# First attention of a six-layer decoder kernel: values stationary in four column groups, sums by a product with ones, context transposed

## The chip, the cores and the metric

The kernel runs on the 8 cores of one Trainium2 chip. Sixteen sequences of 128 tokens are split evenly, two to a core, and no core talks to another. The metric is the device time of one launch, in microseconds (us), of the slowest core. Lower is better.

## What is computed

Six layers follow each other on x (128 tokens of width 256 per sequence), each fed by a layer norm and added to x: causal self-attention, cross-attention over three levels of a context, a mixture of experts, gated linear attention, a masked cross-attention and a ternary linear layer. The change touches the first one only:

```python
q = (x @ Wq).reshape(b, s, h, hd).transpose(0, 2, 1, 3)      # h = 16 heads, hd = 16
...
scores = jnp.einsum('bhqd,bhkd->bhqk', q, k) * a_k
causal = jnp.triu(jnp.ones((s, s), dtype=bool), k=1)
scores = jnp.where(causal, -jnp.inf, scores)
attn = jax.nn.softmax(scores / np.sqrt(hd), axis=-1)
ctx = jnp.einsum('bhqk,bhkd->bhqd', attn, v)
ctx = ctx.transpose(0, 2, 1, 3).reshape(b, s, h * hd)
...
x = x + _L0_attn_ref(_layernorm(x, axis=-1), L0_attn_Wq, L0_attn_Wk, L0_attn_Wv, L0_attn_Wo, L0_attn_bo, L0_attn_rel_emb)
```

The softmax's exponentials are taken first, and the division by their sum comes after the product with the values.

## The kernel before

The program gives each engine a queue written out by hand: one block of code for SP (which issues the DMAs), POOL (GpSimd), ACT (ScalarE), PE (TensorE) and DVE (VectorE), in which the steps are called in the order in which the engine executes them, and semaphores tie the queues together. A step that waits holds up all that stands behind it on its engine. `t` is the sequence (0 or 1), `g` a group of four heads of the first attention, `c` a half of the 256 features (eight heads).

For each sequence the first attention does this. `a_q` and `a_kv` project queries, keys and values. `a_scores(t, g)` puts the scores of four heads into PSUM bank `g`: a causal mask (L914) and the products (L925 for sequence 0, L920 for sequence 1). DVE's `a_lowest(t, g)` scales them by the relative position and takes the row maxima (L1425), and negates these (L1429). ACT's `a_exp(t, g)` takes the exponentials (L568), one instruction per head. PE's `a_turn(t, g)` transposes the four heads' probabilities back into bank `g` (L932), and ACT's `a_pTs(t, g)` copies them to `pT` in SBUF (L575). Then `a_av(t, g)` multiplies them with the values (L945): for each head the transposed probabilities (128 keys by 128 queries) are the stationary operand and the head's 16 value columns, with a column of ones behind them (`VW` = 17), are the moving one. So PSUM, bank `own(t)`, holds per query and head 16 values of the context and the sum of the exponentials. `a_norm(t)` on DVE takes the reciprocals of the 16 sums (L1435) and multiplies the context by them (L1437). The output projection needs the context with the features on the partitions: `a_ctx_T(t)` on PE transposes it in two blocks (L952), ACT's `a_ctxT(t)` copies it to `cxT` (L579), and `a_out(t)` multiplies it with the output weights (L876, which is the line of every projection). DVE's `a_add(t)` adds the result to x (L1443). On it hangs the layer norm of the second attention: statistics (L1393) on DVE, a power on POOL (L392), the application on DVE (L1402), two transposes on PE (`ln_T`, L888), a copy on ACT (L538), and the query projection `x_q`.

PE fills its waits with work of the second attention that needs only the context: `x_k` and `x_v` (projections of the context, L876; `x_v` needs the bank of the second sequence's values, so it waits for ACT's copy `a_vals(1)`), and `x_v_low` (means of the values, L986). The second attention begins while the first is still under way: `x_scores` (L1019), whose scores DVE reduces in `x_max` (L1490, L1491); `x_negate` (L1507) writes the bias of ACT's exponential `x_exp` (L603); `x_turn` (L1038) and `x_av` (L1056) follow.

The lines of the first value product and the normalisation:

```python
m = pe.matmul(PS[:, own(t), h * VW:(h + 1) * VW], pT[:, g, (h % 4) * P:(h % 4 + 1) * P],
              va[:, t, h, :], start=True, stop=True)
...
o = PS[:, own(t), 0:H0 * VW].rearrange("p (h d) -> p h d", h=H0)
dv.reciprocal(o_inv[:, t].unsqueeze(2), o[:, :, HD:VW]).then_inc(S["a_inv"], 1)
```

The other products of the program are of full width, but for a few of the fourth layer, among them one with 32 stationary columns (`g_gk1`, L876 with the tile `l_gk`) and those of L1272 with 32 to 128.

## Time and profile before

| what | value |
|---|---|
| device time, median of 3 runs | 187.41 us (187.26 to 187.63) |
| span of the profiled execution, slowest core (core 0) | 186.2 us |
| spans of the 8 cores in it | 183.1 to 186.2 us |
| PE, matmuls | 166.1 us busy, 89% of the span, 1146 instructions |
| PE, weight loads | 145.5 us, 78% |
| DVE | 128.1 us, 69%, 367 instructions |
| ACT | 100.8 us, 54%, 265 instructions |
| POOL | 89.9 us, 48%, 116 instructions |

The profiled execution's own time is that of the table's second row: the profile gives it as the span from the first to the last instruction of the slowest core, and the runs' device time is 1.2 us above it. Busy shares are of the whole span; PE's ends of matmuls are modelled. An f32 product shows as two passes in the rows, each with its weight load, so four products are "x8"; f32 transposes show as one pass each. The chain of waits follows the work that ended last back through what released it. The granted clock is PE's, as a share of 2.4 GHz.

### The profile page before, as it was taken

Reading aid. Unit: us, or ns where it says so; the run is one execution under the profiler, and the core shown is the slowest. Engines: PE = TensorE matmul, PEld = TensorE weight load, DVE = VectorE, ACT = ScalarE, POOL = GpSimd, SP = SyncE. Lnnn points to the kernel's source line nnn. Section 1 sums busy time; section 2 is a strip of 40 time slices with the busy share of each in tenths; the row PEclk is TensorE's granted clock in tenths of the full one; section 3 lists DMA queues with packets and bytes.
Section 4 is the critical chain, followed back from the end, with each engine's and each line's share of the span. In section 5 each row is a group of like instructions: output and inputs, shape, how many; then the busy total and the mean of one; then the engine's idle time right before and its main releaser. Section 6 shows DMA issues by size and latency. Waiting matters only on the chain.

```text
span 186.2 us, 3436 instructions; the slowest of 8 cores (183.1 to 186.2 us)
## 1 busy us (share of the span) xinstructions
PE 166.1 (89%) x1146; PEld 145.5 (78%) x1146; DVE 128.1 (69%) x367; ACT 100.8 (54%) x265; POOL 89.9 (48%) x116
## 2 busy tenths in 40 slices
PE   7766999989899999988799797999998799999664
PEld 7656988768668799967799696999996696799632
DVE  4416583595886965474986799999988269558462
ACT  0301686447377987734776663877743276520520
POOL 1200696050356383293288898799932404023423
PEclk9997899996999999999999999999999999999999
DMA  5999999997000005810000000000000000000001
GB/s 150 208 304 308 334 341 362 312 320 253 33 0 0 4 4 158 250 60 0 0 2 4 0 0 0 4 0 2 5 0 0 4 0 0 0 4 0 0 2 56
DMA packets 4097, 16.20 MB, mean 87 GB/s; under 512 B 976, under 2 KB 1392, under 8 KB 3056
## 3 DMA queue, kind: packets, MB, share of 16 engines
q1 hardware_dynamic: 4080, 15.99, 27.5%
q8 instruction: 9, 0.15, 0.3%
q14 instruction: 8, 0.07, 0.1%
HBM read 15.72 MB, written 0.26 MB: 86 GB/s over the span
## 4 chain that ended last, share of the span: by engine, by line
PE 59%; DVE 15%; POOL 9%; DMA 6%; issue 5%; ACT 2%; SPq 1%; DVEq 0%; POOLq 0%; ACTq 0%
PE PS L876 15%; PE PS L1180 10%; DMA on_chip_const<-const 6%; PE PS L1195 6%; PE PS L1056 6%; POOL on_chip_halves L452 4%; PE PS L1019 3%; PE PS L1038 3%; DVE on_chip_xn L1402 3%; POOL on_chip_halves L458 2%; PE PS L932 2%; PE PS L925 2%; PE PS L945 2%; POOL on_chip_ln_rs L392 2%; PE PS L1272 2%
## 5 line engine op out<-in xcount | busy, mean ns | idle before, releaser
L1180 PE MATMUL PS<-on_chip_halves 128*128 128x256 f32 x258 | 34.5, 284 | 0.9 <-POOL on_chip_halves L452 0.8
L1180 PEld LDWEIGHTS PS<-on_chip_halves 128*128 128x128 f32 x258 | 32.3, 191 | 1.5 <-POOL on_chip_halves L452 1.5
L452 POOL TENSOR_TENSOR on_chip_halves<-on_chip_e_gu,on_chip_halves 128x512 fp32r<-128x512 f32 x16 | 21.5, 1342 | 3.4 <-ACT on_chip_halves L645 3.4
L1195 PE MATMUL PS<-on_chip_halves 128*128 128x256 f32 (+1 forms) x132 | 19.6, 286 | 3.8 <-DVE on_chip_halves L1704 2.5
L1195 PEld LDWEIGHTS PS<-on_chip_halves 128*128 128x128 f32 (+1 forms) x132 | 17.2, 191 | 4.5 <-issue 3.0
L392 POOL TENSOR_TENSOR on_chip_ln_rs<-on_chip_ln_varsb,on_chip_mhalf 128x1 f32<-128x1 f32 x12 | 6.9, 578 | 27.7 <-DVE on_chip_ln_varsb L1397 27.6
L1704 DVE TENSOR_TENSOR on_chip_halves<-on_chip_work,on_chip_halves 128x256 fp32r<-128x256 f32 (+1 forms) x22 | 15.6, 710 | 1.9 <-ACT on_chip_halves L754 1.9
L1718 DVE SCALAR_TENSOR_TENSOR on_chip_X<-PS,on_chip_comb_sb,on_chip_X 128x256 f32<-128x256 f32 x34 | 14.8, 475 | 0.3 <-PE PS L1195 0.3
L754 ACT ACTIVATE on_chip_halves<-on_chip_work 128x256 fp32r<-128x256 f32 (+1 forms) x22 | 9.1, 412 | 10.7 <-DVE on_chip_work L1699 10.7
L458 POOL TENSOR_TENSOR on_chip_halves<-on_chip_e_dn,on_chip_halves 128x256 fp32r<-128x256 f32 x16 | 14.6, 914 | 0.0
L568 ACT ACTIVATE on_chip_work<-on_chip_work,on_chip_low 128x128 f32<-128x128 f32 x32 | 10.2, 390 | 7.5 <-DVE on_chip_low L1429 7.5
L538 ACT ACTIVATE on_chip_xnT<-PS 128x256 f32<-128x256 f32 x12 | 4.6, 384 | 16.8 <-PE PS L888 16.2
L452 POOL TENSOR_TENSOR on_chip_halves<-on_chip_s_gu,on_chip_halves 128x512 fp32r<-128x512 f32 (+1 forms) x6 | 7.1, 1194 | 12.1 <-ACT on_chip_halves L645 12.1
L1699 DVE TENSOR_TENSOR on_chip_work<-PS,on_chip_work 128x256 f32<-128x256 f32 (+1 forms) x22 | 9.3, 421 | 2.4 <-ACT on_chip_work L747 1.8
L414 POOL TENSOR_TENSOR on_chip_work<-on_chip_kT,on_chip_const 128x1024 f32<-128x1024 f32 x2 | 3.8, 1898 | 14.3 <-ACT on_chip_kT L542 14.3
L888 PE MATMUL PS<-on_chip_const,on_chip_xn 128*128 128x128 f32 x24 | 5.2, 297 | 6.1 <-DVE on_chip_xn L1402 5.0
L1425 DVE CUSTOM_DVE_ANT_0 on_chip_work<-PS,on_chip_nA 128x128 f32<-128x128 f32 x32 | 7.3, 285 | 3.8 <-PE PS L925 3.2
L1402 DVE TENSOR_SCALAR on_chip_xn<-on_chip_X,on_chip_ln_mv,on_chip_ln_rs 128x256 f32<-128x256 f32 x10 | 7.8, 783 | 3.1 <-POOL on_chip_ln_rs L392 3.0
L445 POOL TENSOR_TENSOR on_chip_work<-on_chip_work,on_chip_mx 128x256 f32<-128x256 f32 (+1 forms) x16 | 7.9, 512 | 4.1 <-DVE on_chip_mx L1497 4.1
L645 ACT ACTIVATE on_chip_halves<-on_chip_e_gu 128x512 fp32r<-128x512 f32 x16 | 9.8, 616 | 0.0
L621 ACT ACTIVATE on_chip_work<-PS 128x512 f32<-128x512 f32 (+1 forms) x16 | 8.8, 561 | 1.7 <-PE PS L1038 1.6
L1490 DVE TENSOR_REDUCE on_chip_work<-PS 128x256 f32<-128x512 f32 x8 | 5.5, 687 | 6.0 <-PE PS L1019 6.0
(204 smaller groups left out, 416.7 us busy)
## 6 DMA issues: line engine op xcount, KB each, us to landing
on_chip_e_gu<-e_gu SPq DMA_DIRECT2D x4, 1024.0 KB, 24.9
on_chip_e_dn<-e_dn SPq DMA_DIRECT2D x4, 512.0 KB, 27.3
on_chip_s_gu<-s_gu SPq DMA_DIRECT2D x1, 1408.0 KB, 17.5
on_chip_aw<-aw SPq DMA_DIRECT2D x2, 512.0 KB, 7.0
on_chip_xw<-xw SPq DMA_DIRECT2D x1, 1024.0 KB, 13.5
on_chip_mw<-mw SPq DMA_DIRECT2D x1, 1024.0 KB, 15.1
on_chip_late<-l_vg SPq DMA_DIRECT2D x1, 1024.0 KB, 7.7
on_chip_s_dn<-s_dn SPq DMA_DIRECT2D x1, 768.0 KB, 20.6
```

The costliest lines, as they stand in the source:

```text
L392: gp.tensor_tensor(ln_rs[:, i:i + 1], ln_var[:, i:i + 1], mhalf[:, 0:1], ALU.pow)\
L452: gp.tensor_tensor(half_of(wgu_low[b % NW], b), gate_up_of(b), half_of(wgu_high[b % NW].bitcast(F32), b), ALU.subtract).then_inc(S["w_low" ...
L458: gp.tensor_tensor(wdn_low[0:n, b % NDN], down_of(b), wdn_high.bitcast(F32)[0:n, b % NDN], ALU.subtract)\
L568: k = act.activation(sc[:, t, h, :], sc[:, t, h, :], ACT.Exp, bias=low[:, t, h:h + 1], scale=1.0)
L645: act.activation(half_of(wgu_high[b % NW], b), gate_up_of(b), ACT.Copy).then_inc(S["w_high"], 1)
L876: m = pe.matmul(ps, lhsT(c), rhs(c), start=(c == 0), stop=(c == chunks - 1))
L1056: k = pe.matmul(PS[:, bank, o:o + VW * max(1, 2 * level)], pT2[:, m % 4, i * P:(i + 1) * P], values, start=True, stop=True)
L1180: m = pe.matmul(ps, half_of(w[b % NW], b)[:, g, c, :], x[:, c, :, :].rearrange("p t k -> p (t k)"), start=(i == 0), stop=(i == len(steps) ...
L1195: m = pe.matmul(ps, h[0:n, b % NW, t * P:(t + 1) * P], w[0:n, b % NDN], start=(i == 0 and b in (0, *range(NS, NB))), stop=(i == len(halves ...
L1402: dv.tensor_scalar(xn[:, t], X[:, t], ln_mv[:, i, 0:1], ln_rs[:, i:i + 1], ALU.subtract, ALU.mult)\
L1704: dv.tensor_tensor(hh_low[0:n, b % NW, :], hh[0:n, b % NH, :], hh_high.bitcast(F32)[0:n, b % NW, :], ALU.subtract).then_inc(S["hh_low"], 1)
L1718: k = dv.scalar_tensor_tensor(out=X[:, t], in0=ps, scalar=comb[:, t, w:w + 1], in1=X[:, t], op0=ALU.mult, op1=ALU.add)
```

## The change

The operands of the value product change places. The values of a head become stationary and the transposed probabilities move. A head's 16 value columns alone would fill an eighth of the array, so two heads share a block of 32 stationary columns: `va` now has 32 columns per head, the even head's values in the first 16 and the odd head's in the last 16, with zeros in the rest, and the two products are accumulated on the same 32 partitions of PSUM. Four such pairs stand in the four groups of 32 partitions, so one call `a_av(t, c)` covers eight heads, and its output is the context of feature half `c` already transposed. The sums come from the same kind of product, with a block of ones (`a_ones`) in the values' place, and each sum appears on all 16 partitions of its head. A call has 16 products in place of 4 per group of four heads: `summed` outermost, then `half`, then the group `r`, so that consecutive products go to different groups. `a_norm` takes the reciprocal of 128x256 sums and multiplies 128x256 elements straight into `cxT`. PE's `a_ctx_T` and ACT's `a_ctxT` go. POOL clears the whole of `va` and writes the ones.

```diff
@@ -166,9 +166,8 @@
 
         nA = sb("nA", [P, P])
         kT = sb("kT", [P, T, DC, P])
-        va = sb("va", [P, T, H0, VW])
+        va = sb("va", [P, T, H0, 2 * HD])
         top, low = sb("top", [P, T, H0]), sb("low", [P, T, H0])
-        o_inv = sb("o_inv", [P, T, H0])
         cx = sb("cx", [P, T, D])
         cxT = sb("cxT", [P, T, DC, P])
         kx = sb("kx", [P, DC, T, P])
@@ -195,6 +194,7 @@
         m_hide = sb("m_hide_sb", [P, T, P])
         m_low = sb("m_low_sb", [P, T])
         m_nbq = sb("m_nbq_sb", [P, DC, P])
+        a_ones = m_nbq[:, 0, 0:4 * HD].rearrange("p (a b) -> p a b", a=2)
         m_sum = sb("m_sum", [P, T])
         m_inv = sb("m_inv_sb", [P, T])
 
@@ -402,11 +402,15 @@
 
             gp.memset(xq[:, 0, 0, :], 0.0).then_inc(S["filled"], 1)
             gp.memset(mhalf[:, :], -0.5).then_inc(S["filled"], 1)
-            gp.memset(va[:, :, :, HD:VW], 1.0).then_inc(S["filled"], 1)
+            gp.memset(va[:, :, :, :], 0.0).then_inc(S["filled"], 1)
             gp.memset(vx[:, :, :, HD:VW], 0.75).then_inc(S["filled"], 1)
+            gp.memset(a_ones[:, :, :], 0.0).then_inc(S["filled"], 1)
             gp.wait_ge(S["filled"], 2)
             for t in range(T):
                 ln(L_A, t)
+            gp.wait_ge(S["filled"], 5)
+            for half in range(2):
+                gp.memset(a_ones[:, half, half * HD:(half + 1) * HD], 1.0).then_inc(S["filled"], 1)
 
             def a_keys_by_head(c):
                 gp.wait_ge(S["ld_const"], DMA)
@@ -554,7 +558,8 @@
             def a_vals(t):
                 act.wait_ge(S["a_kv_ps"], t + 1)
                 act.wait_ge(S["filled"], 3)
-                act.activation(va[:, t, :, 0:HD], PS[:, 4 + t, D:2 * D].rearrange("p (h d) -> p h d", h=H0),
+                act.activation(va[:, t].rearrange("p (a b) (c d) -> p a (b c) d", b=2, d=HD)[:, :, 0::3, :],
+                               PS[:, 4 + t, D:2 * D].rearrange("p (a b d) -> p a b d", b=2, d=HD),
                                ACT.Copy).then_inc(S["a_v"], 1)
 
             def x_sig():
@@ -571,12 +576,8 @@
             def a_pTs(t, g):
                 act.wait_ge(S["a_pT_ps"], t * 4 + g + 1)
                 if t:
-                    act.wait_ge(S["a_o_ps"], (t - 1) * 4 + g + 1)
+                    act.wait_ge(S["a_o_ps"], g // 2 + 1)
                 act.activation(pT[:, g, :], PS[:, g, :], ACT.Copy).then_inc(S["a_pT"], 1)
-
-            def a_ctxT(t):
-                act.wait_ge(S["a_cT_ps"], t + 1)
-                act.activation(cxT[:, t], two(PS[:, own(t), 0:D]), ACT.Copy).then_inc(S["a_cT"], 1)
 
             def x_k():
                 act.wait_ge(S["x_k_ps"], 1)
@@ -677,7 +678,6 @@
             a_pTs(0,3)
             a_exp(1,0)
             a_vals(1)
-            a_ctxT(0)
             a_exp(1,1)
             a_pTs(1,0)
             a_exp(1,2)
@@ -688,7 +688,6 @@
             a_pTs(1,2)
             a_pTs(1,3)
             x_exp_low(0,0)
-            a_ctxT(1)
             x_exp(0,0)
             x_exp_low(0,1)
             x_pTs(0,0,0)
@@ -932,25 +931,24 @@
                     m = pe.transpose(PS[:, g, (h % 4) * P:(h % 4 + 1) * P], sc[:, t, h, :], ident)
                 m.then_inc(S["a_pT_ps"], 1)
 
-            def a_av(t, g):
-                if g == 0:
+            def a_av(t, c):
+                if c == 0:
                     pe.wait_ge(S["a_v"], t + 1)
+                    pe.wait_ge(S["filled"], 7)
 
                     if t:
                         pe.wait_ge(S["a_qT"], 1)
                     else:
                         pe.wait_ge(S["a_qh"], DC)
-                pe.wait_ge(S["a_pT"], t * 4 + g + 1)
-                for h in range(4 * g, 4 * g + 4):
-                    m = pe.matmul(PS[:, own(t), h * VW:(h + 1) * VW], pT[:, g, (h % 4) * P:(h % 4 + 1) * P],
-                                  va[:, t, h, :], start=True, stop=True)
+                pe.wait_ge(S["a_pT"], t * 4 + 2 * c + 2)
+                for summed in range(2):
+                    for half in range(2):
+                        for r in range(P // (2 * HD)):
+                            h = HC * c + 2 * r + half
+                            m = pe.matmul(PS[r * 2 * HD:(r + 1) * 2 * HD, own(t), summed * D + c * P:summed * D + (c + 1) * P],
+                                          a_ones[:, half, :] if summed else va[:, t, h, :],
+                                          pT[:, h // 4, (h % 4) * P:(h % 4 + 1) * P], start=(half == 0), stop=(half == 1))
                 m.then_inc(S["a_o_ps"], 1)
-
-            def a_ctx_T(t):
-                pe.wait_ge(S["a_ctx"], t + 1)
-                for c in range(DC):
-                    m = pe.transpose(PS[:, own(t), c * P:(c + 1) * P], cx[:, t, c * P:(c + 1) * P], ident)
-                m.then_inc(S["a_cT_ps"], 1)
 
             def a_out(t):
                 pe.wait_ge(S["a_cT"], t + 1)
@@ -1085,33 +1083,27 @@
             x_k()
             a_scores(0,3)
             a_turn(0,1)
+            a_turn(0,2)
             a_av(0,0)
-            a_turn(0,2)
             a_scores(1,0)
+            a_turn(0,3)
+            a_scores(1,1)
             a_av(0,1)
-            a_turn(0,3)
-            a_av(0,2)
-            a_scores(1,1)
-            a_av(0,3)
             x_v()
-            a_ctx_T(0)
             a_scores(1,2)
             a_turn(1,0)
             a_out(0)
             x_v_low()
             a_scores(1,3)
             a_turn(1,1)
+            ln_T(L_X,0)
             a_av(1,0)
-            ln_T(L_X,0)
-            a_av(1,1)
             x_q(0)
             a_turn(1,2)
             a_turn(1,3)
             x_scores(0,0)
-            a_av(1,2)
-            a_av(1,3)
+            a_av(1,1)
             x_scores(0,1)
-            a_ctx_T(1)
             a_out(1)
             x_turn(0,0,0)
             x_scores(0,2)
@@ -1430,12 +1422,11 @@
                     .then_inc(S["a_low"], 1)
 
             def a_norm(t):
-                dv.wait_ge(S["a_o_ps"], (t + 1) * 4)
-                o = PS[:, own(t), 0:H0 * VW].rearrange("p (h d) -> p h d", h=H0)
-                dv.reciprocal(o_inv[:, t].unsqueeze(2), o[:, :, HD:VW]).then_inc(S["a_inv"], 1)
+                dv.wait_ge(S["a_o_ps"], (t + 1) * DC)
+                dv.reciprocal(cx[:, t], PS[:, own(t), D:2 * D]).then_inc(S["a_inv"], 1)
                 dv.wait_ge(S["a_inv"], t + 1)
-                dv.tensor_tensor(cx[:, t].rearrange("p (h d) -> p h d", h=H0), o[:, :, 0:HD],
-                                 over(o_inv[:, t], 2, HD), ALU.mult).then_inc(S["a_ctx"], 1)
+                dv.tensor_tensor(cxT[:, t].rearrange("p c q -> p (c q)"), PS[:, own(t), 0:D], cx[:, t], ALU.mult)\
+                    .then_inc(S["a_cT"], 1)
 
             def a_add(t):
                 dv.wait_ge(S["a_out_ps"], t + 1)
```

The order of PE's queue moves with it. In the first sequence, from the turn of heads 4 to 7 (L932 before, L931 now) to the value projection `x_v` (L876, L875), it was before:

```order
L932 MATMUL PS<-on_chip_const,on_chip_work 128x128 x4
L945 MATMUL PS<-on_chip_va,on_chip_work 128x17 x4
L932 MATMUL PS<-on_chip_const,on_chip_work 128x128 x4
L914 MATMUL PS<-on_chip_mask_r 128x512
L920 MATMUL PS<-on_chip_work,on_chip_qT 128x512
L945 MATMUL PS<-on_chip_va,on_chip_work 128x17 x4
L932 MATMUL PS<-on_chip_const,on_chip_work 128x128 x4
L945 MATMUL PS<-on_chip_va,on_chip_work 128x17 x4
L914 MATMUL PS<-on_chip_mask_r 128x512
L920 MATMUL PS<-on_chip_work,on_chip_qT 128x512
L945 MATMUL PS<-on_chip_va,on_chip_work 128x17 x4
L876 MATMUL PS<-on_chip_xw,on_chip_ctxT 128x256 x4
```

and is now:

```order
L931 MATMUL PS<-on_chip_const,on_chip_work 128x128 x8
L948 MATMUL PS<-on_chip_work,on_chip_va 32x128 x8
L948 MATMUL PS<-on_chip_work,on_chip_m_nbq_sb 32x128 x8
L913 MATMUL PS<-on_chip_mask_r 128x512
L919 MATMUL PS<-on_chip_work,on_chip_qT 128x512
L931 MATMUL PS<-on_chip_const,on_chip_work 128x128 x4
L913 MATMUL PS<-on_chip_mask_r 128x512
L919 MATMUL PS<-on_chip_work,on_chip_qT 128x512
L948 MATMUL PS<-on_chip_work,on_chip_va 32x128 x8
L948 MATMUL PS<-on_chip_work,on_chip_m_nbq_sb 32x128 x8
L875 MATMUL PS<-on_chip_xw,on_chip_ctxT 128x256 x4
L913 MATMUL PS<-on_chip_mask_r 128x512
```

The turn of heads 8 to 11 has moved ahead of the first value products (the two turns now read x8), which need it no more than before but stand behind it. Each call L948 (eight products with `va`, eight with the ones in `m_nbq_sb`) covers what two rows L945 did, and the second call comes after both score blocks of sequence 1.

In the second sequence, from the turn of heads 4 to 7 to the context's transposes and the output projection, it was before:

```order
L932 MATMUL PS<-on_chip_const,on_chip_work 128x128 x4
L945 MATMUL PS<-on_chip_va,on_chip_work 128x17 x4
L888 MATMUL PS<-on_chip_const,on_chip_xn 128x128 x2
L945 MATMUL PS<-on_chip_va,on_chip_work 128x17 x4
L876 MATMUL PS<-on_chip_xnT,on_chip_xw 128x128 x4
L932 MATMUL PS<-on_chip_const,on_chip_work 128x128 x8
L1019 MATMUL PS<-on_chip_late,on_chip_xq 128x512
L945 MATMUL PS<-on_chip_va,on_chip_work 128x17 x8
L1019 MATMUL PS<-on_chip_late,on_chip_xq 128x512
L952 MATMUL PS<-on_chip_const,on_chip_cx 128x128 x2
```

and is now:

```order
L931 MATMUL PS<-on_chip_const,on_chip_work 128x128 x4
L887 MATMUL PS<-on_chip_const,on_chip_xn 128x128 x2
L948 MATMUL PS<-on_chip_work,on_chip_va 32x128 x8
L948 MATMUL PS<-on_chip_work,on_chip_m_nbq_sb 32x128 x8
L875 MATMUL PS<-on_chip_xnT,on_chip_xw 128x128 x4
L931 MATMUL PS<-on_chip_const,on_chip_work 128x128 x8
L1017 MATMUL PS<-on_chip_late,on_chip_xq 128x512
L948 MATMUL PS<-on_chip_work,on_chip_va 32x128 x8
L948 MATMUL PS<-on_chip_work,on_chip_m_nbq_sb 32x128 x8
L1017 MATMUL PS<-on_chip_late,on_chip_xq 128x512
L875 MATMUL PS<-on_chip_aw,on_chip_cxT 128x256 x2
```

The layer norm's transposes (L888, L887) have moved ahead of all value products of this sequence; the first call stands whole between them and the query projection (L876, L875 with `xw`), and the second call, as before, between the two first scores of the second attention (L1019, L1017). The context's transposes (L952) are gone. On DVE the order of the queue is unchanged; there the reciprocal reads 128x256 in place of 128x16.

## Rows read from the trace of the kernel before

**Rows 1.** The page: the clock granted to PE, in 40 slices of the span.
```profile
PEclk9997899996999999999999999999999999999999
```

**Rows 2.** Chain of waits of core 0, 31 to 44 us: start, us, what.
```profile
31.44 0.80 PE PS L945 x8
...
35.80 0.88 PE PS L876 x4
...
39.62 1.94 DVE on_chip_xn L1402
```

**Rows 3.** Timeline of PE, core 0: start, us busy, engine, line, operation.
```profile
25.22 0.96 PE L945 MATMUL PS<-on_chip_va,on_chip_work 128*128 128x17 f32 x8
...
32.08 1.97 PE L876 MATMUL PS<-on_chip_xw,on_chip_ctxT 128*128 128x256 f32 x8
33.89 0.38 PE L952 MATMUL PS<-on_chip_const,on_chip_cx 128*128 128x128 f32 x2
34.03 0.48 PE L914 MATMUL PS<-on_chip_mask_r 128*128 128x512 f32 x1
...
35.20 0.60 PE L932 MATMUL PS<-on_chip_const,on_chip_work 128*128 128x128 f32 x4
...
41.88 0.96 PE L945 MATMUL PS<-on_chip_va,on_chip_work 128*128 128x17 f32 x8
42.69 1.33 PE L876 MATMUL PS<-on_chip_xnT,on_chip_xw 128*128 128x128 f32 x8
...
47.07 1.86 PE L945 MATMUL PS<-on_chip_va,on_chip_work 128*128 128x17 f32 x16
48.78 1.10 PE L1019 MATMUL PS<-on_chip_late,on_chip_xq 128*128 128x512 f32 x2
```

**Rows 4.** Timeline of ACT, core 0.
```profile
24.83 1.28 ACT L568 ACTIVATE on_chip_work<-on_chip_work,on_chip_low 128x128 f32<-128x128 f32 x4
...
26.28 0.58 ACT L575 ACTIVATE on_chip_work<-PS 128x512 f32<-128x512 f32 x1
```

**Rows 5.** Timeline of DVE, core 0.
```profile
32.27 0.26 DVE L1435 RECIPROCAL on_chip_o_inv<-PS 128x16 f32<-128x16 f32 x1 [3.08 <-PE PS L945]
...
49.00 0.25 DVE L1435 RECIPROCAL on_chip_o_inv<-PS 128x16 f32<-128x16 f32 x1
...
49.62 0.35 DVE L1507 TENSOR_SCALAR on_chip_x_bias_sb<-on_chip_mx 128x4 f32<-128x4 f32 x1
```

**Rows 6.** Weight loads by form: busy us, mean ns of one, idle before.
```profile
L876 PEld LDWEIGHTS PS<-on_chip_xnT,on_chip_l_gk 128*32 128x32 f32 x8 | 0.7, 109 | 0.3 <-issue 0.2
L1272 PEld LDWEIGHTS PS<-on_chip_work 128*64 128x64 f32 x8 | 0.6, 136 | 0.2
```

**Rows 7.** Timeline of PE at 145 us: a product with 32 stationary columns.
```profile
145.75 0.62 PE L876 MATMUL PS<-on_chip_xnT,on_chip_l_gk 128*32 128x128 f32 x4
146.31 2.05 PE L876 MATMUL PS<-on_chip_xnT,on_chip_late 128*128 128x128 f32 x16
```

**Rows 8.** DVE groups by form: reciprocals, and a multiply out of PSUM.
```profile
L1515 DVE RECIPROCAL on_chip_o_inv<-PS 128x24 f32<-128x24 f32 x4 | 1.2, 305 | 4.2 <-PE PS L1056 4.2
...
L1437 DVE TENSOR_TENSOR on_chip_cx<-PS,on_chip_o_inv 128x256 f32<-128x256 f32 x2 | 0.8, 424 | 0.1
...
L1435 DVE RECIPROCAL on_chip_o_inv<-PS 128x16 f32<-128x16 f32 x2 | 0.5, 254 | 3.1 <-PE PS L945 3.1
...
L1843 DVE RECIPROCAL on_chip_m_inv_sb<-on_chip_m_sum 128x1 f32<-128x1 f32 x2 | 0.3, 158 | 0.6 <-ACT on_chip_work L831 0.6
```

**Rows 9.** Window 43.49 to 46.90 us of core 0: busy by engine, PEclk, DMA share, GB/s.
```profile
43.49:46.90 3.41, 3.41 (x13) 2.71 (x13) 1.03 (x4) 2.24 (x6) 0.00 (x0) 0.50 0.57 211
```

**Rows 10.** Timeline of DVE, core 3.
```profile
38.84 1.92 DVE L1402 TENSOR_SCALAR on_chip_xn<-on_chip_X,on_chip_ln_mv,on_chip_ln_rs 128x256 f32<-128x256 f32 x1
...
46.79 0.25 DVE L1435 RECIPROCAL on_chip_o_inv<-PS 128x16 f32<-128x16 f32 x1
```

**Rows 11.** Timeline of POOL, core 0, at the start.
```profile
4.80 1.22 POOL L392 TENSOR_TENSOR on_chip_ln_rs<-on_chip_ln_varsb,on_chip_mhalf 128x1 f32<-128x1 f32 x2 [3.67 <-DVE on_chip_ln_varsb L1397]
```

2 lines of the change are left out of this document (1 added, 1 removed).

## The prediction

> **What bounds the kernel now.** The page shows the matrix engine, PE, busy for most of the span, so I read the stretch of the first attention (about 15 to 52 us) in the chain of waits and then in the timelines of PE, ACT and DVE. In the chain the value products (L945) are links of 0.80 us each, the output projection is one of 0.88 us, and the longest link that is not PE's is the DVE instruction that applies the second layer norm, issued at 39.62 us [rows 2]. From 25 to 40 us PE has nearly always something to do, so work added to its queue is paid in full there. From 47 us on, the normalisation of the second sequence (reciprocal at 49.00 us) stands in DVE's queue directly ahead of the bias of the second attention's first exponential, 49.62 us [rows 5]: what is added there is paid too. I read nothing after 57 us as changed: the queues behind it are the same, and I let it move as a whole. The clock granted to PE falls in two places on this core, one of them inside the stretch: 0.50 from 43.49 to 46.90 us, which is the lower of its two levels (1.2 of 2.4 GHz), after it had stood about a microsecond waiting for that layer norm [rows 1, 9].
>
> **The change, part by part.** Sums are made against the profiled execution, span 186.2 us. The median of the runs, 187.41 us, is 1.2 us above that span, and I add the difference of the sum to the median. About 0.2% (0.4 us) is what a measurement of this kernel can tell from nothing.
>
> *One call of value products.* The old unit is four heads: four products, two passes of PE each (f32), 0.80 us, or 0.10 per pass; a pass moves only 17 columns but loads 128 stationary ones [rows 2]. The new unit is eight heads: 16 products, each again two passes, now with 32 stationary and 128 moving columns. A pass of 128 moving columns takes 0.11 us (four passes of 256 columns: 0.88) [rows 2]. The trace has a product with 32 stationary and 128 moving columns too: four passes from 145.75 to 146.31 us, 0.56 us, so 0.44 of passes and 0.12 for going into this form and out of it [rows 7]. All of them write the same 32 partitions, so no row shows whether products to different column groups run beside each other. In the program two passes of one product follow each other on one group, and the next product goes to the next group. If groups overlap and passes begin in program order, the second pass of a product waits for its first, and the first pass of the next product runs beside it: one product per 0.11 us, plus up to 0.027 us for its weights (a load of 64 columns takes 136 ns, one of 32 takes 109 [rows 6]). So a call takes 16 x 0.11 + 0.12 = 1.88 us at least and 16 x 0.137 + 0.12 = 2.31 at most; I take 2.10, the middle. The bounds beyond that are no overlap, 32 x 0.11 + 0.12 = 3.64, and all four groups at the pace of the loads, 32 x 0.027 + 0.12 = 0.98. I take the two-fold overlap since it follows from the order of the passes.
> A rule speaks for more: by the Trainium skill, "TensorEngine Tiling (Array Packing)", section "Theoretical Speedup", a stationary side of up to 32 columns gives up to 4x. By that rule the call takes what the second bound gives, which is the first rival.
>
> *Four terms on the path.* (1) First sequence. Old: from 25.22 us to the value projection at 32.08 [rows 3]. New: the turn of heads 8 to 11 now stands ahead of the value products and must wait for their exponential, which ends at 24.83 + 1.28 = 26.11; the products then wait for the copy that ends at 26.28 + 0.58 = 26.86 [rows 4], so they start at 26.93. Behind them come two score blocks of 1.17 us (34.03 to 35.20 [rows 3]), one turn of 0.44 (four passes) and two calls: 26.93 + 2.34 + 0.44 + 4.20 = 33.91, against 32.08: +1.83. The two transposes of the context that followed are gone, -0.14 (33.89 to 34.03 [rows 3]). Together +1.7. (2) Second sequence: between the transpose of the layer norm and the query projection stood one old unit, 41.88 to 42.69, 0.81 us [rows 3], under which ScalarE's copy was hidden. Now the whole first call stands there: 2.10 - 0.81 = +1.3. (3) Behind the first scores of the second attention one call replaces two units, 47.07 to 48.78 [rows 3]: 2.10 - 1.71 = +0.4. (4) The reciprocal. It read 16 sums per partition in 254 ns, 24 in 305, and one in 158 [rows 8]: 6.4 ns per element between 16 and 24 and again between 1 and 16. Now it reads 256: 254 + 240 x 6.4 = 1790 ns, +1.54 us each time. For the first sequence it is hidden: it starts at about 34.1 us and the multiply (424 ns [rows 8]) is done at 36.4, while PE's value projection, scores and turn run until 37.3. If that cover went, up to 1.54 us would be added. For the second it lies ahead of the bias of the first exponential [rows 5]: +1.5.
> By the Trainium skill, "VectorE: DVE Perf Modes", section "Walkthrough: the 8-slice pipeline in each mode", a reciprocal iterates with a repeat count of 8 at 0.96 GHz, 8.3 ns per element, an estimate of 2.29 us; the sum would be 0.5 higher. The rows here say 6.4.
>
> *Terms at nothing.* ScalarE's two context copies (L579) go; the first lay under PE's scores, the second under DVE's work, and both are already inside the waits counted above. The bigger memsets on POOL come before its first power, for which it idles 3.67 us at the start [rows 11]. The copy of the values keeps its 256 elements. The late DVE writes into the tile that lends its space to the ones come some 100 us afterwards.
>
> Sum: 1.7 + 1.3 + 0.4 + 1.5 = **+4.9 us**, so **192.3 us**. With calls of 1.88 and 2.31 us, which count four times, it is +4.0 and +5.8. What the clock does is the other unknown: from the layer norm's instruction to the second reciprocal core 0 took 49.00 - 39.62 = 9.38 us with the lower clock in it, core 3 46.79 - 38.84 = 7.95 without [rows 2, 5, 10], so 1.4 us hang on one such stretch. The change makes PE's wait for the layer norm longer (the old unit that filled 0.8 us of it moves behind it), so I expect the slowest core to keep its stretch. This likeliest case by itself is 191.0 to 194.3.
>
> **Rivals.**
> *All four groups run at once.* A call is 0.98 us. Then (1) is bound by ScalarE: the value projection waits for the copy that stands behind the exponential of the first new scores, and (1) comes to about 0; (2) is +0.2, (3) adds nothing since DVE gets there later, (4) stays +1.5. Sum +1.7, 189.1 us. For it speaks that the products address four groups in turn; against it that each has two passes in a row on one group.
> *No overlap.* A call is 3.64 us: (1) is +4.8, (2) +2.8, (3) +1.9, (4) +1.5, sum +11.0, 198.4 us. For it: no row shows two products at once. Against it: every product has its own quarter of the array and of the partitions.
> *Faster: the array stays busy and the clock holds.* Place: the slowest core from 40 to 48 us. Price: -1.4 us, the stretch at the lower clock [rows 9], if wider moving sides keep the clock up where 17 columns did not. It decides only if the rest costs less than 1.4: calls of about 1 us, and a reciprocal that goes at the pace of the multiply, 0.42 us, so that (4) is 0.2. Then 0 + 0.2 + 0.2 - 1.4 = -1.0, 186.4 us. Against it: the three reciprocals lie on one line.
>
> **How the numbers follow.** Likeliest case 0.63; four groups 0.18; no overlap 0.14; faster 0.05, of which I give 0.01 to a cancellation within 0.2%, and 0.01 more of the four-group case. The range goes from 188.8, just below the four-group case, to 194.6, above the likeliest one's upper end; left out are no overlap and faster, 0.19. Faster by over 0.2%: 0.04. Within 0.2%: 0.02. Slower: 0.94.
>
> **What would show it.** In the changed kernel's profile: calls of L948 that start 0.11 to 0.14 us apart per product (0.03 per pass means four groups, 0.22 per product none); a reciprocal L1426 of 1.8 us; the value projection at 33.9 us on a core whose first scores start at 15.5; the query projection 3.0 later than before, the second reciprocal 3.4 later, the bias behind it 4.9 later; everything after it shifted alike. A reciprocal near 0.4 us, or a call near 1 us, would make the prediction wrong in size, both together in sign; so would half-clock stretches on all cores or on none.

## The result, and the profile after

The changed kernel takes 189.58 us (median of 4 runs, 189.10 to 190.91); the kernel before, run beside it, 187.52 us (187.26 to 188.61). The ratio is 1.013, 95% interval 1.0088 to 1.0172: about 2.1 us slower, where 4.9 were forecast. The direction is right and the time lies in the range. But the likeliest case (191.0 to 194.3) did not happen: what happened is the first rival, all four groups at once, which had been worked out to 189.1. The prediction itself names a call near 1 us as the sign that it is wrong in size; the time lies in the range only because the range was drawn down to take in that rival.

The page of the changed kernel, slowest core (core 3): span and busy time, granted clock in 40 slices.
```profile
span 187.6 us, 3559 instructions; the slowest of 8 cores (186.0 to 187.6 us)
...
PE 163.2 (87%) x1206; PEld 141.2 (75%) x1206; DVE 131.8 (70%) x367; ACT 100.1 (53%) x263; POOL 90.9 (48%) x119
...
PEclk9858999999969999999999999999999999999999
```
PE has 60 more instructions than before and is 2.9 us less busy; DVE is 3.7 us busier. The dip of the clock that stood at the tenth digit before [rows 1] now stands at the twelfth (51.6 to 56.3 us).

The chain of waits of core 3: start, us, what.
```profile
27.55 1.08 PE PS L948 x32
...
32.90 0.28 ACT on_chip_va L561
...
33.31 1.96 PE PS L875 x8
...
40.63 1.93 DVE on_chip_xn L1394
...
43.04 1.01 PE PS L948 x32
...
48.83 1.67 DVE on_chip_cx L1426
50.52 0.42 DVE on_chip_cxT L1428
50.95 0.09 DVE on_chip_x_bias_sb L1498
51.06 1.15 ACT on_chip_work L604 x4
```
A call of 32 passes is a link of 1.0 us. The reciprocal L1426 is a link that the chain did not have, directly ahead of the bias L1498, as forecast.

The timeline of PE on the same core shows the call by itself, and the waits that the change made or lengthened (in brackets: idle time, and what ended it).
```profile
26.70 0.66 PE L931 MATMUL PS<-on_chip_const,on_chip_work 128*128 128x128 f32 x4 [1.88 <-ACT on_chip_work L573]
27.55 0.64 PE L948 MATMUL PS<-on_chip_work,on_chip_va 128*32 128x128 f32 x16 [0.18 <-ACT on_chip_work L580]
27.98 0.65 PE L948 MATMUL PS<-on_chip_work,on_chip_m_nbq_sb 128*32 128x128 f32 x16
28.55 0.50 PE L913 MATMUL PS<-on_chip_mask_r 128*128 128x512 f32 x1
...
33.31 1.96 PE L875 MATMUL PS<-on_chip_xw,on_chip_ctxT 128*128 128x256 f32 x8 [0.86 <-ACT on_chip_va L561]
...
51.00 1.13 PE L875 MATMUL PS<-on_chip_aw,on_chip_cxT 128*128 128x256 f32 x4 [1.95 <-DVE on_chip_cxT L1428]
52.26 0.86 PE L1036 MATMUL PS<-on_chip_const,on_chip_work 128*128 128x128 f32 x4
52.91 1.92 PE L1017 MATMUL PS<-on_chip_late,on_chip_xq 128*128 128x512 f32 x2
```
The first call starts at 27.55 us and the next work at 28.55: 1.00 us. One at a time, 32 passes of 0.11 us would be 3.5 us. The single records of this call show how it comes about: the first passes of four different products start at 27.545, 27.551, 27.558 and 27.565 us, and behind each of them come seven more passes of the same group, about 0.11 us apart. So each group works through its own eight passes (8 x 0.11 = 0.9 us) beside the other three. The last row is a block of scores that takes 1.0 us at the full clock; here it took 1.92, in the dip.

The timeline of DVE, core 3, answers to [rows 5, 8]:
```profile
32.51 1.76 DVE L1426 RECIPROCAL on_chip_cx<-PS 128x256 f32<-128x256 f32 x1 [0.93 <-PE PS L948]
...
48.75 1.75 DVE L1426 RECIPROCAL on_chip_cx<-PS 128x256 f32<-128x256 f32 x1
50.52 0.42 DVE L1428 TENSOR_TENSOR on_chip_cxT<-PS,on_chip_cx 128x256 f32<-128x256 f32 x1
50.87 0.16 DVE L1498 TENSOR_SCALAR on_chip_x_bias_sb<-on_chip_mx 128x4 f32<-128x4 f32 x1
```

**A common ruler.** Cores start their first scores at different times (14.1 to 16.5 us in these two kernels), so in all that follows times are counted from a core's first score instruction, L913 (L914 before), to four points: the first and the second addition of a_add, the first bias of x_negate, and the fifth x_max, the first of the second sequence (its second instruction). On cores without a half-clock stretch on the way, the kernel before has 20.66, 34.37, 32.16 and 43.56 us; the changed one 21.13, 36.15, 34.29 and, with a stretch of half clock that begins at 51 to 53 us, 46.2. The mean over all eight cores of the absolute time of the fifth x_max is 59.65 us before and 61.78 after: +2.1 us, which is what the runs show as a whole. So all of the loss has arisen by then. Some executions are slower, with a lower clock on one die, whatever the kernel: the ratios leave them out, and as the profiled execution of e0_after is one of them, no conclusion below hangs on its count of stretches.

The windows of the changed kernel from 50.5 to 54.5 us, for PE: length, busy, PEclk, DMA share, GB/s; core 2 and core 6.
```profile
50.50:54.50 4.00, 3.88 (x15) 0.57 0.00 0
...
50.50:54.50 4.00, 3.35 (x23) 1.00 0.00 0
```
Core 2 does 15 passes in 4 us at a mean clock of 0.57, core 6 does 23 at 1.00. Five of eight cores (2, 3, 4, 5, 7) have such a stretch here, at 1.2 instead of 2.4 GHz; before, none had.

### The profile page after: what moved, and what is told of

It is laid out like the page before. It is cut to its first block, busy times and chain, and to the rows that moved or that the text cites. A ratio compares the mean times of both kernels' runs of the same rounds, so it can differ in the third digit from the quotient of the medians.

```text
span 187.6 us, 3559 instructions; the slowest of 8 cores (186.0 to 187.6 us)
## 1 busy us (share of the span) xinstructions
PE 163.2 (87%) x1206; PEld 141.2 (75%) x1206; DVE 131.8 (70%) x367; ACT 100.1 (53%) x263; POOL 90.9 (48%) x119
## 3 DMA queue, kind: packets, MB, share of 16 engines
q1 hardware_dynamic: 4080, 15.99, 26.7%
## 4 chain that ended last, share of the span: by engine, by line
PE 58%; DVE 17%; POOL 8%; ACT 6%; issue 5%; DMA 4%; SPq 0%; DVEq 0%; ACTq 0%; POOLq 0%
PE PS L875 17%; PE PS L1172 10%; PE PS L1054 6%; PE PS L1187 6%; DMA on_chip_aw<-aw 4%; PE PS L1017 4%; PE PS L1036 4%; POOL on_chip_halves L456 4%; DVE on_chip_xn L1394 2%; POOL on_chip_halves L462 2%; ACT on_chip_work L573 2%; PE PS L1264 2%; POOL on_chip_ln_rs L392 2%; DVE on_chip_work L1417 1%; DVE on_chip_low L1421 1%
## 5 line engine op out<-in xcount | busy, mean ns | idle before, releaser
L887 PE MATMUL PS<-on_chip_const,on_chip_xn 128*128 128x128 f32 x24 | 5.1, 295 | 6.8 <-DVE on_chip_xn L1394 5.7
L1054 PEld LDWEIGHTS PS<-on_chip_vx,on_chip_work 128*128 128x128 f32 x64 | 9.0, 200 | 1.0 <-issue 1.0
## 6 DMA issues: line engine op xcount, KB each, us to landing
on_chip_mw<-mw SPq DMA_DIRECT2D x1, 1024.0 KB, 14.1
```

The source lines that it names most:

```text
L1054: k = pe.matmul(PS[:, bank, o:o + VW * max(1, 2 * level)], pT2[:, m % 4, i * P:(i + 1) * P], values, start=True, stop=True)
```

## The experiments

Ratios are to the kernel before, run on the same chip; the runs were made in four groups, each on a chip of its own (e1, e2, e3, e5; e0, e6, e7, e8; e4, e9, e10; e11). Idle is PE's wait right ahead of the second output projection (in e8 there are two, before and behind the context's transposes). The last column counts the cores (of 8) that have a half-clock stretch that begins at 24 to 30, 41 to 45, and 50 to 54 us.

| kernel | ratio (95%) | idle | bias | 2nd a_add | 5th x_max | half clock |
|---|---|---|---|---|---|---|
| before | 1 | 0.47 | 32.16 | 34.37 | 43.56 | 0, 2, 0 |
| after | 1.013 (1.0088 to 1.0172) | 1.95 | 34.29 | 36.15 | 46.18 | 2, 1, 5 |
| e0_after | 1.0081 (1.0046 to 1.0116) | 1.96 | 34.29 | 36.15 | 46.19 | 2, 1, 7 |
| e1_short_recip | 1.0016 (0.9974 to 1.0057) | 0.45 | 32.79 | 34.84 | 44.01 | 2, 0, 0 |
| e2_one_group | 1.0311 (1.0224 to 1.0398) | 1.25 | 38.18 | 40.04 | 49.21 | 0, 0, 0 |
| e3_warm | 1.0069 (1.0019 to 1.0118) | 0 | 34.29 | 36.15 | 45.33 | 2, 0, 0 |
| e4_act_inverse | 1.0015 (0.9974 to 1.0055) | 0.35 | 32.69 | 34.54 | 43.72 | 0, 0, 0 |
| e5_vals_early | 1.0104 (1.0062 to 1.0146) | 1.96 | 33.38 | 35.23 | 44.41 | 2, 0, 4 |
| e6_split | 1.0046 (1.0012 to 1.0080) | 1.16 | 33.49 | 35.34 | 44.52 | 4, 1, 0 |
| e7_split_vals | 1.0013 (0.9977 to 1.0048) | 1.15 | 32.66 | 34.52 | 43.69 | 1, 1, 0 |
| e8_before_long | 1.012 (1.0072 to 1.0168) | 1.39 + 0.47 | 34.38 | 36.60 | 46.98 | 0, 2, 7 |
| e9_halves | 1.0004 (0.9967 to 1.0041) | 0.91 | 32.46 | 34.31 | 43.49 | 3, 2, 0 |
| e10_before_vals | 1.0026 (0.9989 to 1.0063) | 0.47 | 32.23 | 34.45 | 43.64 | 0, 6, 0 |
| e11_all | none | 0.35 | 31.92 | 33.77 | 42.95 | 3, 0, 0 |

The three points are of one core without a stretch between its first scores and them, except the fifth x_max of after, e0 and e8, which have the one at 50 to 54 us. A stretch that ends before the first scores can still leave 0.1 us: so it is in the rows of e7 and e10.

**e0_after**: the changed kernel, unedited, beside the second group.

> The changed kernel as it is, beside the others of this group. Theory: ratio to the kernel before 1.008 to 1.017, the second a_add 36.2 us after the first scores on a core without a half-clock stretch before it (before: 34.4). Rival (chip alone decides): ratio under 1.003.

1.0081; this interval overlaps that of the first measurement, and all three points return within 0.02 us. The change costs about 1%: 0.8% here, 1.3% in the first measurement.

**e1_short_recip.** Leaves out: only 16 of the 256 sums of each partition are inverted, and the multiply repeats those.
```diff
-dv.reciprocal(cx[:, t], PS[:, own(t), D:2 * D])
+dv.reciprocal(cx[:, t, 0:H0], PS[:, own(t), D:D + H0])
```

> Leaves out part of the computation: of the 256 sums per partition only the first 16 are inverted, so the reciprocal reads 128x16 as in the kernel before, and the multiply spreads these 16. Everything else is as in the changed kernel (189.58 us). Theory A (the 128x256 reciprocal of the second sequence, 1.75 us, stands ahead of the second attention's first bias, so 1.5 us of the loss are its): the second reciprocal takes 0.25 us, the bias comes 1.5 us earlier relative to that reciprocal's start, PE's wait ahead of the output projection shrinks from 1.95 us to about 0.5, and the time falls by 1.3 to 1.9 us, to 187.7 to 188.3. Theory B (the reciprocal is hidden and the loss comes from PE going into and out of the narrow form and from the waits of the first sequence): the time stays within 0.4 us of 189.6.

The bias comes at 32.79 instead of 34.29: 1.50 us earlier, which is 1.75 less the 0.25 of a reciprocal of 16 elements, all of it. PE's wait at the output projection falls from 1.95 to 0.45:
```profile
48.50 1.13 PE L875 MATMUL PS<-on_chip_aw,on_chip_cxT 128*128 128x256 f32 x4 [0.45 <-DVE on_chip_cxT L1428]
```
What is left of the change at the bias, 32.79 - 32.16 = 0.63 us, is the cost of the calls and of their order. In time the ratio is 1.0016, on 187.52 us 187.8, as theory A had it.

**e2_one_group.** The same 32 passes of a call, with the column group as the outermost loop.
```diff
-for summed in range(2):
-    for half in range(2):
-        for r in range(P // (2 * HD)):
+for r in range(P // (2 * HD)):
+    for summed in range(2):
+        for half in range(2):
```

> The same products, but the loop over the column group is outermost: the eight passes of one group of 32 columns follow each other before the next group's begin. Theory A (passes begin in the order of the program; the four-fold overlap of the changed kernel needs consecutive products on different groups): 32 passes of 0.11 us, a call of 3.5 us in place of 1.0, no two passes of a call start within 0.05 us except at a change of group, and the time is 6 to 10 us longer, 196 to 200 us. Theory B (each group has a queue of its own and PE takes passes ahead out of order): calls stay near 1.0 to 1.3 us and the time within 1 us of 189.6.

A call now takes 2.4 us instead of 1.0; theory A had 3.5, and 6 to 10 us on the changed kernel where 3.4 were found. The timeline of PE, the last call (begun at 48.25, core 3), at its first change of group and at its end:
```profile
48.25 0.62 PE L948 MATMUL PS<-on_chip_work,on_chip_va 128*32 128x128 f32 x4
48.71 0.27 PE L948 MATMUL PS<-on_chip_work,on_chip_m_nbq_sb 128*32 128x128 f32 x1
48.72 0.30 PE L948 MATMUL PS<-on_chip_work,on_chip_va 128*32 128x128 f32 x1
48.82 0.27 PE L948 MATMUL PS<-on_chip_work,on_chip_m_nbq_sb 128*32 128x128 f32 x1
48.85 0.27 PE L948 MATMUL PS<-on_chip_work,on_chip_va 128*32 128x128 f32 x1
48.93 0.27 PE L948 MATMUL PS<-on_chip_work,on_chip_m_nbq_sb 128*32 128x128 f32 x1
48.96 0.27 PE L948 MATMUL PS<-on_chip_work,on_chip_va 128*32 128x128 f32 x1
49.04 0.27 PE L948 MATMUL PS<-on_chip_work,on_chip_m_nbq_sb 128*32 128x128 f32 x1
...
49.97 0.27 PE L948 MATMUL PS<-on_chip_work,on_chip_m_nbq_sb 128*32 128x128 f32 x1
50.00 0.27 PE L948 MATMUL PS<-on_chip_work,on_chip_va 128*32 128x128 f32 x1
50.11 0.60 PE L948 MATMUL PS<-on_chip_work,on_chip_m_nbq_sb 128*32 128x128 f32 x4
50.64 0.70 PE L1017 MATMUL PS<-on_chip_late,on_chip_xq 128*128 128x512 f32 x1
```
Passes of one group go 0.11 us apart. A group has four passes with `va` and then four with the ones; the next group's first pass (48.72) starts right behind this group's fifth (48.71), and its last three (48.82, 48.93, 49.04) come after that, though the program has them first. So passes to different groups do not begin in the order of the program, which is the premise of theory A; and they do not all run freely either, as theory B had it. A new group starts every 0.47 us, beside the second half of the one ahead, and the call takes 2.39 us. What lets three passes of a group stand back while the next group begins, and no more, the trace does not show. Nothing but the order differs from the changed kernel, so it is the turn through the four groups that makes the call short. The second a_add comes 3.9 us later (40.04 against 36.15). The run is also a test of the rest of the forecast's sum, against the kernel before. With 2.39 us in the place of 2.10, term (1) is +2.3 and the chip shows 22.97 - 20.66 = 2.31 at the first a_add; terms (1) to (4) are +6.1 and the bias moved by 38.18 - 32.16 = 6.02. In time it is 1.0311, on 187.5 us +5.8 (interval 4.2 to 7.5).

**e3_warm.** Ten products without a use fill PE's wait for cxT.
```diff
 x_scores(0,1)
+keep_warm(10,3)
 a_out(1)
```

> Adds ten products with the identity into a free bank, 20 passes of about 0.11 us, where PE waits for the context of the second sequence (1.95 us ahead of the output projection). Theory A (the half-clock stretch that begins between 51 and 53 us on five of eight cores follows from this wait and costs the slowest cores about a microsecond): no core shows a stretch there, and the slowest core gets 0.5 to 1.2 us faster even though the projection may start 0.2 us later, so 188.4 to 189.1. Theory B (the stretch costs nothing since DVE and ACT set the pace there): the stretch goes and the time stays within 0.4 us of 189.6, or is up to 0.3 longer.

Bias and a_add stay where they were (34.29, 36.15), so the filling takes nothing from DVE's path; no core has the stretch at 50 to 54 us any more, and the fifth x_max is at 45.33 instead of 46.18 to 46.27. The stretch costs 0.9 us on these cores; over the five cores of the changed kernel that have one it is 0.5 to 0.9. PE's timeline, core 1:
```profile
47.27 2.40 PE L882 MATMUL PS<-on_chip_const 128*128 128x128 f32 x20
49.50 1.03 PE L875 MATMUL PS<-on_chip_aw,on_chip_cxT 128*128 128x256 f32 x4
...
51.13 1.02 PE L1017 MATMUL PS<-on_chip_late,on_chip_xq 128*128 128x512 f32 x2
```
In time it is 1.0069, not to be told from e0's 1.0081, so the 0.5 to 1.2 us that theory A gave the slowest core are not seen there.

**e4_act_inverse.** ScalarE forms the inverse as exp(-ln(sum)); DVE only multiplies.
```diff
+act.activation(cx[:, t], PS[:, own(t), D:2 * D], ACT.Ln)
+act.activation(cx[:, t], cx[:, t], ACT.Exp, scale=-1.0)
-dv.reciprocal(cx[:, t], PS[:, own(t), D:2 * D])
```

> The reciprocal is taken from DVE: ScalarE forms it as exp(-ln(sum)), two instructions of 128x256 (0.36 us each by the copies L556 and L561), for the first sequence behind its copy of the values, for the second ahead of L614. Theory A (the 1.75 us in DVE's queue are what delays the bias): the bias of the first exponential comes 1.3 to 1.5 us earlier than in the changed kernel, PE's wait at the output projection falls from 1.95 us to about 0.9, no half-clock stretch at 51 to 53 us; ratio to the kernel before 0.998 to 1.003. Rival: changing the function on ScalarE costs more than an instruction each time, the exponentials behind it come later, and the time is not under the changed kernel's (1.008).

Theory A, with more gained than it said. The bias is 1.6 us earlier than in the changed kernel (1.3 to 1.5 forecast), PE's wait is 0.35 us (0.9 forecast), no core has a half-clock stretch at any of the three places, and the ratio is 1.0015. It is more than the difference between 1.75 and 0.8 us because ScalarE starts as soon as the sums are there, while DVE has the score maxima ahead of its reciprocal. ACT's and PE's timelines, core 5:
```profile
47.13 0.38 ACT L584 ACTIVATE on_chip_cx<-PS 128x256 f32<-128x256 f32 x1 [1.28 <-PE PS L956]
47.55 0.42 ACT L586 ACTIVATE on_chip_cx<-on_chip_cx 128x256 f32<-128x256 f32 x1
```
```profile
48.48 1.13 PE L883 MATMUL PS<-on_chip_aw,on_chip_cxT 128*128 128x256 f32 x4 [0.35 <-DVE on_chip_cxT L1434]
```
Two instructions of 0.4 us do what DVE needs 1.75 for. The second starts 0.42 us after the first, with no load of a table between them, and the whole kernel has the same five loads as the changed one. By the Trainium skill, "ScalarE: Activation LUTs", section "Table sets: the hidden batching unit", one set of tables holds both the logarithm and the exponential; the trace agrees. So the rival, a price for the change of function, falls.

**e5_vals_early.** ScalarE copies the second sequence's values before that sequence's first exponentials.
```diff
-a_exp(1,0)
 a_vals(1)
+a_exp(1,0)
```

> ScalarE copies the second sequence's values before the exponential of its first scores, not behind it; nothing else moves. Theory A (0.5 us of the loss stem from the first sequence, where PE waits 0.86 us for that copy ahead of the value projection of the context): the wait goes, the projection starts right behind the second call, and the time falls by 0.5 to 0.9 us, to 188.7 to 189.1. Theory B (another wait takes its place, DVE's reciprocal of the first sequence being late for the output projection): the projection of the context starts earlier, the output projection does not, and the time stays within 0.3 us of 189.6.

The value projection no longer waits (31.20 us on core 1, 15.80 after its first scores; changed kernel 16.81, before 16.05), and bias and a_add come 0.91 us earlier. PE's wait for cxT stays 1.96 us, and the stretch behind it stays on four cores. In time nothing is to be seen of it, against theory A: 1.0104, an interval that overlaps the changed kernel's. Why the 0.91 us do not show there stays open.

**e6_split** and **e7_split_vals.** The reciprocal in two halves; the first (128 elements) stands in DVE's queue where DVE is idle, behind the first call, and PE's second call waits for it. e7 is this and e5's move.
```diff
+if c:
+    pe.wait_ge(S["a_inv"], t * DC + c)
...
+def a_inverse(t, c):
+    dv.wait_ge(S["a_o_ps"], t * DC + c + 1)
+    dv.reciprocal(cx[:, t, c * P:(c + 1) * P], PS[:, own(t), D + c * P:D + (c + 1) * P])
...
 x_values_low()
+a_inverse(1,0)
 x_max(0,0)
```


> The reciprocal is split by half of the heads; the first half (128 elements, 0.95 us) goes into DVE's queue right behind the first call of value products, where DVE stands idle (before L1417 for the first sequence, before L1481 for the second). Theory A (the second reciprocal of 1.75 us lies on the path up to the bias of the first exponential): the reciprocal behind the score maxima is 0.95 us instead of 1.75, so cxT, the output projection and the bias come 0.8 us earlier, PE's wait of 1.95 us at 51.0 us becomes 1.15, and the time falls by 0.8 us against the changed kernel, ratio to it 0.996. Theory B (the time comes from the order of PE's queue alone): no change, the wait at the output projection is the same.

> The split reciprocal of e6_split, and ScalarE copies the values of the second sequence ahead of the first exponentials of that sequence, so that the value projection x_v no longer waits 0.86 us for it. Theory: the two are in series, so they add: second a_add 34.4 to 34.6 us after the first scores, ratio to the kernel before 1.000 plus or minus 0.003; if PE's shorter wait at the output projection also ends the half-clock stretch at 51 to 53 us, under 1.000. Rival (the gains are given back behind the layer norm of the first sequence): as e6_split alone.

e6: the bias is 0.80 us earlier, as theory A had it, and no core has the stretch at 50 to 54 us, though PE still waits 1.16 us. e7: the two gains add up (34.52). Its ratio holds 1, and the changed kernel beside it, e0, does not.
```profile
47.41 0.95 DVE L1428 RECIPROCAL on_chip_cx<-PS 128x128 f32<-128x128 f32 x1
48.39 0.42 DVE L1433 TENSOR_TENSOR on_chip_cxT<-PS,on_chip_cx 128x256 f32<-128x256 f32 x1
```
(DVE's timeline of e6, core 3.) 128 elements take 0.95 us, 256 take 1.75: 6.3 ns for each more.

**e8_before_long.** The kernel before, with a second, useless reciprocal of 240 elements ahead of each reciprocal of a_norm.
```diff
+dv.reciprocal(cx[:, t, 0:240], PS[:, own(t), 0:240])
 dv.reciprocal(o_inv[:, t].unsqueeze(2), o[:, :, HD:VW])
```

> The kernel before, with one more reciprocal of 128x240 elements into a tile that is overwritten right after, ahead of each of the two reciprocals of a_norm: the cost of the long reciprocal by itself, with the old PE order. Each takes 0.25 + 224 x 0.0064 = 1.7 us. Theory A: the second is on the path in full, the first by up to 0.9 us (PE's transposes stand behind it), so +1.7 to +2.5 us, ratio 1.009 to 1.013, about what the whole change costs. Theory B: both lie under PE's work, ratio under 1.003.

Theory A. First a_add 21.38 (+0.72), bias +2.22, second a_add +2.23; ratio 1.012 (1.0072 to 1.0168), as much as the whole change. And seven of eight cores have the half-clock stretch at 50 to 54 us, with the old value products, the old order and the old transposes in place. PE's timeline, core 5:
```profile
50.03 0.44 PE L952 MATMUL PS<-on_chip_const,on_chip_cx 128*128 128x128 f32 x2 [1.39 <-DVE on_chip_cx L1438]
50.95 1.13 PE L876 MATMUL PS<-on_chip_aw,on_chip_cxT 128*128 128x256 f32 x4 [0.47 <-ACT on_chip_cxT L579]
51.98 0.91 PE L1038 MATMUL PS<-on_chip_const,on_chip_work 128*128 128x128 f32 x4
52.68 1.91 PE L1019 MATMUL PS<-on_chip_late,on_chip_xq 128*128 128x512 f32 x2
```
So the stretch follows from the long reciprocal, not from 32-column products.

**e9_halves, e10_before_vals.** e9 is e7 with the multiply split too. e10 is e5's move in the kernel before.
```diff
+dv.wait_ge(S["a_inv"], t * DC + c + 1)
+dv.tensor_tensor(cxT[:, t, c], PS[:, own(t), c * P:(c + 1) * P], cx[:, t, c * P:(c + 1) * P], ALU.mult)
```


> As e7_split_vals, and the multiply is split by half of the heads too, so that for the second sequence only 0.95 + 0.25 us instead of 0.95 + 0.42 us stand between the last sums and cxT. Theory: another 0.15 to 0.2 us, the second a_add 34.3 to 34.4 us after the first scores, ratio to the kernel before 0.997 to 1.002, no half-clock stretch at 51 to 53 us. Rival: the second call of value products now waits for the first half's multiply, and the landmark is that of e7_split_vals (34.5) or later.

> The kernel before with ScalarE's copy of the second sequence's values ahead of the first exponentials of that sequence. It gained 0.9 us up to the second a_add in the changed kernel. Theory (the wait for that copy is new, made by the short calls and the moved turn): in the kernel before it gains nothing, second a_add 34.3 to 34.6 us after the first scores, ratio 0.998 to 1.002. Rival (it is a gain that was there before): up to 0.9 us, second a_add at 33.5, ratio 0.995.

e9: another 0.21 us (34.31), of which 0.07 lie ahead of the first a_add on the core that was read for e7, so 0.14 are the edit's; ratio 1.0004: no faster than before. e10: 34.45 against 34.37, nothing gained. The wait for the values is the change's own: with the short calls PE gets to the value projection before ScalarE has copied them. Unlooked for: six of eight cores of e10 have the stretch that begins at 41 to 43 us, two in the kernel before. I have no row that says why.

**e11_all.** e4 and e5 together, and nine idle products (2.0 us in the trace) ahead of the transpose of the first layer norm.

> What gained in the changed kernel, together: the inverse on ScalarE as in e4_act_inverse, the copy of the second sequence's values ahead of its first exponentials, and nine idle products of PE (about 1.6 us, into a part of a bank that the next call overwrites) in PE's wait of 1.6 us for the layer norm. Theory: the gains are in series, second a_add 34.55 - 0.93 = 33.6 to 33.8 us after the first scores (before: 34.37), no half-clock stretch between 40 and 56 us on any core, ratio to the kernel before 0.993 to 0.998. Rival: the earlier work meets a wait of its own, or the idle products end late and push the transpose back; the landmark stays at 34.2 or later and the ratio is 0.999 to 1.003.

The landmark is as forecast: 33.77, 0.6 us earlier than the kernel before has it, and 42.95 against 43.56 at the fifth x_max, with no stretch between 40 and 56 us. The times settle nothing: 189.80 us (187.43 to 193.56, 6 runs) beside 188.94 (187.55 to 195.02, 11 runs) for the kernel before; the spreads lie over each other and there is no ratio. Three of its cores have a stretch that begins at 26 to 27 us, which brings the first a_add to 21.8 or 21.9 instead of 20.2; and the idle products end late, so that the transpose comes 0.18 us later than in e5 (25.30 against 25.12 after the first scores). That this version beats the kernel before is not shown.

## Where the prediction was right and where it was wrong

*The call of value products: wrong, and it carried the rest.* The step was "since it follows from the order of the passes": two passes in a row on one group would hold the next product back, so a two-fold overlap, 2.10 us. Measured: 1.01 us for three of the four calls (the fourth is followed by a wait). The step that fails is the premise that passes begin in the order of the program: e2's rows show three passes of one group starting after the next group's first, and in the changed kernel a product's second pass starts 0.1 us after the first passes of the three products behind it. e2 also shows that the order of products still counts, 1.0 us in turn and 2.4 group by group. That the bound for four groups, 0.98, was met is in part luck: its 0.027 us per pass is the difference between two weight loads (136 and 109 ns), while the rows show the passes of one group 0.109 us apart and four groups side by side, a quarter of which happens to be 0.027 too. The Trainium skill, "TensorEngine Tiling (Array Packing)", section "Theoretical Speedup", has up to four times for a stationary side of up to 32; the trace agrees, with 1.01 us where 32 passes one by one would be 3.5.

*Terms (1) to (3), the sequence of calls: 3.4 us forecast, 0.63 measured at the bias (e1 against before).* At the value projection the changed kernel is 0.76 us later (16.81 against 16.05 on core 3), not 1.83. The rival's mechanism for this place, that ScalarE's queue then sets the value projection, is what the trace shows (0.86 us waiting for L561), and e5 takes it away; without it the first sequence is even 0.4 us ahead of the kernel before (20.22 against 20.66 at the first a_add), which is what term (1) gives with calls of 1.0 us, -0.5. The rival had put this place at about 0; it is 0.47 at the first a_add. With calls of 2.39 us (e2) the same terms come out to 0.1 us, so it is the call alone that was mis-sized in them. From the first a_add to the bias e1 needs 11.66 us and the kernel before 11.50, so terms (2) and (3) together are 0.16 us where 1.7 were forecast.

*Term (4), the reciprocal: right.* 1790 ns forecast from the line through the three reciprocals [rows 8], 1752 measured; on the path +1.54 forecast, +1.50 measured (e1). The figure of 2.29 us worked out from "VectorE: DVE Perf Modes", section "Walkthrough: the 8-slice pipeline in each mode" of the Trainium skill does not hold here: 1.75 us, or 6.3 ns per element, not 8.3. In the first sequence the reciprocal was taken as hidden; e1 has the same first a_add as the changed kernel (21.13), so it is.

*What was left out: the shorter way to the output projection.* ScalarE's context copy and the two transposes are gone from the second sequence. Before, the addition followed the bias by 34.37 - 32.16 = 2.21 us, now by 36.15 - 34.29 = 1.86: 0.35 us are given back there. I had let everything behind the bias shift alike. So the rival's 189.1, near the 189.6 measured, is not its sum come true either: it had 0, 0.2, 0 and 1.5, and what was found is 0.63 and 1.50, less 0.35, with the clock's share on top.

*The clock: wrong in place.* I expected the slowest core to keep the stretch that it had at 43.5 us [rows 9]. PE's wait for that layer norm did grow, from 0.88 to 1.68 us, but the stretches at 41 to 45 us did not: over all runs 10 of 24 cores have one with the short wait, 6 of 80 with the long one. The stretch appeared instead behind the output projection, on five of eight cores, where PE now waits 1.95 us. e1, e3, e4, e6 and e8 tie it to that wait: filled or shortened to 1.16 us or less it is gone on all cores, and with the wait made in the old kernel by the reciprocal alone it is there on seven. So at this place the wait is the cause; its length alone does not decide, as the layer norm's wait of 1.68 us shows. Against the mean of the cores: without stretches the fifth x_max would be 45.33 - 43.56 = 1.77 us later. The mean over the eight cores of one profiled execution each, counted from their first scores, went from 44.20 to 46.42. So the stretches of half clock cost 0.64 us per core before (0.21 by the first a_add, 0.44 at 43 us) and 1.09 after (0.42, 0.21, and 0.46 behind the output projection): +0.45, and 1.77 + 0.45 is the 2.2 that was found. The stretches move from execution to execution, so this last share is the least certain.

As a sum: calls and order +0.63, reciprocal +1.50, shorter way to the output projection -0.35, clock +0.45: +2.2 us, less 0.1 by which the cores happened to start earlier.

*What can be told from nothing.* I had put it at 0.2%; the intervals here are 0.4% to either side, so shares of less than about 0.8 us are read from the points in the traces, not from the times.

## What to carry to other kernels

Products with a 32-column stationary side are to be issued in turn over the four column groups: 32 passes took 1.0 us in that order and 2.4 one group after another. But a sum that is laid out along partitions by a product with ones has to be inverted element by element, and it is on the slower engine's queue that the price appears: move the inverse to an engine that has time (0.8 us on ScalarE for 1.75 on DVE), or split it so that half runs before the last sum arrives. A new wait of PE of about 2 us can cost more than itself: here a stretch at half clock followed it on half of the cores or more.

## What the runs showed of the hardware

- Passes with 32 stationary and 128 moving columns start 0.109 us apart on one column group, and four groups run side by side (a call of 32 passes in 1.01 us). In e2 the last three passes of a group start after the first of the next, though the program issues them ahead of it.
- At the output projection, a wait of PE of 1.96 us (two waits of 1.39 and 0.47 in e8) was followed by a stretch at half clock on 4 to 7 of 8 cores; in the ten kernels where the wait at this place is 1.25 us or less no core shows one. What picks the cores is not shown. On a core of the changed kernel that has it the stretch costs 0.5 to 0.9 us.
- The wait ahead of L931 at 26.7 us has grown with the moved turn, from 0.94 to 1.88 us, and may have a like effect, which no run tests by itself: on 2 of 8 cores the clock is halved around 25 to 30 us, and the first a_add is then at 22.1 instead of 21.1. The kernels with the old order (before, e8, e10) show it on none of 24 cores, those with the new one on 21 of 88, though in two of these, e2 and e4, on none.
- Reciprocals on DVE: 16, 128, 240 and 256 elements per partition took 0.25, 0.95, 1.65 and 1.75 us.
